# Bias rows of the category table written by VectorE, its last bank summed behind x0's turn, chunk 4 reordered, and squeeze sums in two operations

## What was changed

VectorE writes the table's two bias rows, 96 and 97, itself: row 96 is the rounded 1 + bias, row 97 is what is missing, with its sign turned, and the levels' matrix holds -1.0 in both columns of these rows where it had 1.0 in three. The matmuls of `mark` with the bias row are gone from `table_bank`. The table's last bank (1, 1) is summed after x0's turn. Around chunk 4 the order of the products and the chunk's steps is another. `field_sums` only sums the fields; the squeeze at a tile's end is one product over 2 x 5 weights, one reduction and one addition.

```diff
 # TensorE
 def table_bank(h, j):
-    mm(table_acc(h, j), mark[:, :], b0_row[0:1, at:at + w], start=True, stop=False)
     for k in range(2):
         ins = mm(table_acc(h, j), cate_cols[:, k, :], slots[TABLE + 2 * h + k][...],
-                 start=False, stop=(k == 1))
+                 start=(k == 0), stop=(k == 1))
 # unit(), first product of a half
-    pe.wait_ge(s_tbl, 2)
-    mm(accs[j], lev_t[:, t, :], table[:, ...], start=True, stop=False)
+    pe.wait_ge(s_tbl, 1)
+    mm(accs[j], lev_t[0:TOP + 2, t, :], table[:, ...], start=True, stop=False)
 # the order
 early(13)
+chunk_turn(4)
 early(14)
-chunk_turn(4)
+chunk_hidden(4)
 early(15)
-chunk_hidden(4)
 chunk_scores(4)
-for h, j in ((0, 0), (0, 1), (1, 0), (1, 1)):
+for h, j in ((0, 0), (0, 1), (1, 0)):
     table_bank(h, j)
 x0_turn(0, FIRST, FIRST)
+table_bank(1, 1)
 chunk_turn(FIRST)
 # ScalarE
 early_out(13)
+chunk_copy(4)
 early_out(14)
-chunk_copy(4)
 early_out(15)
 ...
 table_hi(0)
+x0_out(0)
 table_hi(1)
-x0_out(0)
 # VectorE, in the loop over chunks 0 to 4
+if n == 1:
+    table_bias()
 ...
 table_lo(0)
+x0_out(0)
 table_lo(1)
-x0_out(0)
+def table_bias():
+    of = table[TOP:TOP + 2, :]
+    v.done(nc.vector.tensor_copy(of, b0_row[:, :]))
+    v.wait()
+    v.done(nc.vector.scalar_tensor_tensor(
+        out=of, in0=f32(of), scalar=ident[TOP:TOP + 2, TOP + 1:TOP + 2], in1=b0_row[:, :],
+        op0=ALU.mult, op1=ALU.subtract))
 def field_sums(t):
-    v.done(nc.vector.tensor_reduce(z[:, t, :], fields_of(t), AX_X, ALU.add))
-    v.done(nc.vector.tensor_copy(pre[:, t, :], gate_w[:, Z_B1:Z_W2]))
-    for f in range(NV):
-        v.wait()
-        v.done(nc.vector.scalar_tensor_tensor(
-            out=pre[:, t, :], in0=gate_w[:, Z_W1 + f * SE:Z_W1 + (f + 1) * SE], scalar=z[:, t, f:f + 1],
-            in1=pre[:, t, :], op0=ALU.mult, op1=ALU.add))
+    v.done(nc.vector.tensor_reduce(z[:, t, 0:NV], fields_of(t), AX_X, ALU.add))
 # end_tile
-    v.done(nc.vector.scalar_tensor_tensor(
-        out=squeeze[:, :], in0=gate_w[:, Z_W1 + NV * SE:Z_B1], scalar=z_hist[:, 0:1],
-        in1=pre[:, t, :], op0=ALU.mult, op1=ALU.add))
+    v.done(nc.vector.tensor_tensor(z_by_w[:, :, :], gate_w[:, Z_W1:Z_B1].rearrange("p (f i) -> p i f", i=SE),
+                                   z[:, t, :].unsqueeze(1).broadcast_to([P, SE, NF]), ALU.mult))
+    v.wait()
+    v.done(nc.vector.tensor_reduce(squeeze[:, :], z_by_w[:, :, :], AX_X, ALU.add))
+    v.wait()
+    v.done(nc.vector.tensor_tensor(squeeze[:, :], squeeze[:, :], gate_w[:, Z_B1:Z_W2], ALU.add))
```

More of the change, by code:

```diff
@@ L35 @@
 LOW = 32
+TOP = 96
 INS = ['r_item_emb_d128', 'r_item_id', 'r_likes_level', 'r_views_level', 'r_item_seq',
@@ L209, in build @@
             mm_rows = r.put("mm_rows", [P, D])
-            mark = r.put("mark", [1, P])
             levels_p = r.put("levels_p", [P, 2, NT], I32)
@@ L256, in build @@
             r.fill("fill_x2_lo", 4 * TILE)
-            b0_row = x0b[1][0:1, :]
+            b0_row = x0b[1][TOP:TOP + 2, :]
         with ExitStack() as stack:
@@ L324, in build @@
         b_rows = sb("b_rows", [LOW + 1, N1 + N2], F32R)
-        table = sb("table", [P, TD], F32R)
+        table = sb("table", [TOP + 2, TD], F32R)
         one_hot_b = sb("one_hot_b", [P, NT, 2, 3, LV])
@@ L332, in build @@
         gate_w = sb("gate_w", [P, NZ])
-        z = sb("z", [P, NT, NV])
-        pre = sb("pre", [P, NT, SE])
-        z_hist = sb("z_hist", [P, 1])
+        z = sb("z", [P, NT, NF])
+        z_by_w = sb("z_by_w", [P, SE, NF])
         squeeze = sb("squeeze", [P, SE])
@@ L449, in build @@
         SMALL, LATE = [], []
-        MARK = 2 * LV
         def marks(x):
@@ L577, in _ @@
                 late(b_in[p:p + 1, N1:N1 + N2], row('L0_rec_b2'))
-            late(b0_row[:, :], a['L0_rec_cross_bias'][0:1, :])
+            late(b0_row[:, :], a['L0_rec_cross_bias'][0:1, :].broadcast_to([2, TD]))
             late(iota_row[:, :], iota_in.rearrange("l a -> a l").broadcast_to([P, LV]))
@@ L740, in table_hi @@
                 act.wait_ge(s_tab, h + 1)
-                nc.scalar.copy(table[:, h * SLOT:h * SLOT + HALF_N[h]],
-                               (pA, pH)[h][:, 0:HALF_N[h]]).then_inc(s_tbh, 1)
+                nc.scalar.copy(table[0:TOP, h * SLOT:h * SLOT + HALF_N[h]],
+                               (pA, pH)[h][0:TOP, 0:HALF_N[h]]).then_inc(s_tbh, 1)
             def x0_fields(t):
@@ L970, in _ @@
             dve.wait_ge(s_late, 16 * len(LATE))
-            v.done(nc.vector.memset(mark[:, :], 0.0))
             v.done(nc.vector.memset(cate_cols[:, :, :], 0.0))
             v.done(nc.vector.memset(low_rows[:, :], 0.0))
-            v.wait()
+            v.done(nc.vector.tensor_scalar(b0_row[:, :], b0_row[:, :], 1.0, None, ALU.add))
+            v.wait(1)
             v.done(nc.vector.memset(low_rows[LOW:2 * LOW, :], -1.0))
-            v.done(nc.vector.tensor_scalar(b0_row[:, :], b0_row[:, :], 1.0, None, ALU.add))
-            v.done(nc.vector.memset(marks(mark[:, :])[:, :, MARK:MARK + 1], 1.0))
             for j in range(2):
@@ L1071, in end_tile @@
                 v.wait()
-                v.done(nc.vector.tensor_reduce(z_hist[:, :], hist[:, t % 2, 0, :], AX_X, ALU.add))
+                v.done(nc.vector.tensor_reduce(z[:, t, NV:NF], hist[:, t % 2, 0, :], AX_X, ALU.add))
                 v.wait()
-                v.done(nc.vector.scalar_tensor_tensor(
-                    out=squeeze[:, :], in0=gate_w[:, Z_W1 + NV * SE:Z_B1], scalar=z_hist[:, 0:1],
-                    in1=pre[:, t, :], op0=ALU.mult, op1=ALU.add))
+                v.done(nc.vector.tensor_tensor(z_by_w[:, :, :], gate_w[:, Z_W1:Z_B1].rearrange("p (f i) -> p i f", i=SE),
[4 more added lines that the diff above has]
+                v.done(nc.vector.tensor_tensor(squeeze[:, :], squeeze[:, :], gate_w[:, Z_B1:Z_W2], ALU.add))
                 v.wait()
@@ L1119, in table_lo @@
                 dve.wait_ge(s_tbh, h + 1)
-                part_of = table[:, h * SLOT:h * SLOT + HALF_N[h]]
+                part_of = table[0:TOP, h * SLOT:h * SLOT + HALF_N[h]]
                 nc.vector.scalar_tensor_tensor(
-                    out=part_of, in0=f32(part_of), scalar=low_rows[:, 0:1],
-                    in1=(pA, pH)[h][:, 0:HALF_N[h]], op0=ALU.mult, op1=ALU.add).then_inc(s_tbl, 1)
+                    out=part_of, in0=f32(part_of), scalar=low_rows[0:TOP, 0:1],
+                    in1=(pA, pH)[h][0:TOP, 0:HALF_N[h]], op0=ALU.mult, op1=ALU.add).then_inc(s_tbl, 1)
             def mix(i):
@@ L1215, in constants @@
                 for i in range(2):
-                    v.done(nc.vector.memset(marks(lev_b[:, i, :])[:, :, MARK:MARK + 1], 1.0))
+                    v.done(nc.vector.memset(lev_b[:, i, TOP:TOP + 2], -1.0))
                 v.wait(2)
@@ L1515, in table_bank @@
                     pe.wait_ge(s_ah, FIRST)
-                w, at = acc_width(2 * h + j), (2 * h + j) * BANK
-                mm(table_acc(h, j), mark[:, :], b0_row[0:1, at:at + w], start=True, stop=False)
+                w = acc_width(2 * h + j)
                 for k in range(2):
@@ L1570, in unit @@
                         at = (2 * h + j) * BANK
-                        mm(accs[j], lev_t[:, t, :], table[:, at:at + acc_width(2 * h + j)], start=True, stop=False)
+                        mm(accs[j], lev_t[0:TOP + 2, t, :], table[:, at:at + acc_width(2 * h + j)], start=True, stop=False)
                 if u < SPLIT:
```

## The program it belongs to

```python
scores  = where(item_seq == 0, -1e9, relu(x @ aw1 + ab1) @ aw2 + ab2)
hist    = einsum('bs,bsd->bd', softmax(scores), seq_emb)
sparse  = stack([like_feat, view_feat, item_id_feat, item_img_feat, hist], axis=1)   # (512, 5, 128)
z       = mean(sparse, axis=-1)
w       = sigmoid(relu(z @ se_w1 + se_b1) @ se_w2 + se_b2)                           # squeeze: 5 -> 2 -> 5
se      = sparse * w[:, :, None]
dnn_in  = concatenate([se, bilinear products of se], axis=1)                         # x0, 1920 columns
xc = dnn_in
for i in range(2):
    xc = dnn_in * (xc @ cross_K[i] + cross_bias[i]) + xc
# then two layers with layer norm and gelu, and a sigmoid
```

## Baseline

| | before |
|---|---|
| time, median of 3 | 560.39 us |
| time of the profiled execution | 560.44 us |
| its span | 558.6 us |
| PE busy | 525.0 us (94%) |
| DVE busy | 333.5 us (60%) |
| ACT busy | 165.7 us (30%) |
| POOL busy | 204.6 us (37%) |
| chain that ended last | PE 73%, DVE 19%, ACT 3%, issue 3%, DMA 1% |

### Profiler output for the unedited kernel

How to read it: one execution, slowest core, us unless ns; L and a number is a source line. 1 busy time by engine, 2 the same in 40 slices (tenths; PEclk the granted TensorE clock), 3 DMA queues, 4 the chain that set the end, 5 groups by cost and what they waited for, 6 DMA issues and landing times.

```text
span 558.6 us, 6581 instructions
## 1 busy us (share of the span) xinstructions
PE 525.0 (94%) x2382; PEld 356.8 (64%) x2382; DVE 333.5 (60%) x765; ACT 165.7 (30%) x234; POOL 204.6 (37%) x219
## 2 busy tenths in 40 slices
PE   3799999899899999999999889999999999999997
PEld 2446543555455555555555677788888888888885
DVE  2445567357778888786596998535436345352235
ACT  2254532313122221232214765313123122121314
POOL 6777777777777777777000000000000000000011
PEclk9999997999899999999999999999999999999999
DMA  4774569765477776876647986542342432313000
GB/s 127 264 291 157 198 215 351 270 214 167 147 266 212 253 215 194 272 232 207 229 142 279 369 285 185 150 130 70 96 116 72 118 95 71 114 56 114 0 1 1
DMA packets 61887, 97.00 MB, mean 174 GB/s; under 512 B 9479, under 2 KB 40262, under 8 KB 61855
## 3 DMA queue, kind: packets, MB, share of 16 engines
q1 hardware_dynamic: 55327, 83.20, 45.6%
q0 software_dynamic: 6528, 13.38, 8.5%
HBM read 88.69 MB, written 7.87 MB: 173 GB/s over the span
## 4 chain that ended last, share of the span: by engine, by line
PE 73%; DVE 19%; ACT 3%; issue 3%; DMA 1%; SPq 0%; POOL 0%; POOLq 0%; DVEq 0%; ACTq 0%
PE pA L1684 9%; PE pA L1685 9%; PE pA L1686 9%; PE pA L1575 9%; PE pH L1427 6%; PE pA L1465 4%; DVE hist L1035 4%; DVE p_t L998 3%; PE pH L1575 2%; PE pT L1407 2%; PE pM L1444 2%; PE pT L1726 2%; PE pT L1728 2%; PE pT L1727 2%; DVE k_split L984 2%
## 5 line engine op out<-in xcount | busy, mean ns | idle before, releaser
L665 POOL DMA_INDIRECT seq<-in_L_rec_item_table,idx x200 | 195.5, 978 | 61.0 <-issue 61.0
L675 POOL TENSOR_TENSOR spread<-spread,minus_half 128x1 f32<-128x1 f32 x8 | 4.4, 552 | 283.9 <-DVE spread L1346 283.9
L1575 PE MATMUL pA<-k_slot,x0T 128*128 128x512 f32 x220 | 97.2, 581 | 0.0
L1684 PE MATMUL pA<-x,w_hi 128*128 128x512 f32 x225 | 88.0, 391 | 0.0
L1686 PE MATMUL pA<-x,w_lo 128*128 128x512 f32 x225 | 87.6, 389 | 0.0
L1685 PE MATMUL pA<-x,w_hi 128*128 128x512 f32 x225 | 87.6, 389 | 0.0
L809 ACT CAST w_hi<-w_raw 128x1920 fp32r<-128x1920 f32 (+1 forms) x19 | 32.8, 1724 | 126.2 <-PE pA L1686 106.8
L1575 PEld LDWEIGHTS pA<-k_slot,x0T 128*128 128x128 f32 x220 | 40.2, 193 | 37.1 <-issue 34.7
L1195 DVE SCALAR_TENSOR_TENSOR xf<-pA,vec,x0T 128x512 f32<-128x512 f32 x15 | 11.3, 750 | 76.1 <-PE pA L1686 76.1
L1035 DVE SCALAR_TENSOR_TENSOR hist<-seq,exps,hist 128x128 f32<-128x128 f32 x200 | 54.4, 344 | 0.7
L984 DVE TENSOR_TENSOR w_lo<-w_raw,w_hi 128x1920 fp32r<-128x1920 f32 (+1 forms) x19 | 38.9, 2047 | 19.9 <-ACT w_hi L809 19.9
(11 more groups left out here) (229 smaller groups left out, 727.8 us busy)
## 6 DMA issues: line engine op xcount, KB each, us to landing
k_slot<-in_L_rec_cross_K SPq DMA_DIRECT2D x48, 512.0 KB, 5.2
k_slot<-in_L_rec_cross_K SPq DMA_DIRECT2D x48, 448.0 KB, 4.3
w_raw<-in_L_rec_cross_K SPq DMA_DIRECT2D x14, 960.0 KB, 5.6
early_rows<-k_slot SPq DMA_DIRECT2D x8, 512.0 KB, 3.1
w_raw<-in_L_rec_w SPq DMA_DIRECT2D x5, 768.0 KB, 4.5
early_rows<-k_slot SPq DMA_DIRECT2D x8, 448.0 KB, 2.8
seq<-in_L_rec_item_table,idx POOLq DMA_INDIRECT x200
mix_rows<-early_rows SPq DMA_DIRECT2D x6, 512.0 KB
```

The lines of the kernel that those rows point to most:

```text
L665: nc.gpsimd.indirect_dma_start(seq[n % RING][:, q, :], None, items, bass.IndirectOffsetOnAxis(ap=idx[:, t, s0 + q:s0 + q + 1], axis=0))\
L1575: ins = mm(accs[j], x0T[:, t, k, :], slots[slot_of(u)][:, j * BANK:j * BANK + acc_width(2 * h + j)], start=False, stop=(k == KT - 1))
L1684: mm(acc, hi, x1[:, :, 0, k, :], start=(k == 0), stop=False)
```

## A guess before measuring

TensorE was taken to set the pace around the change, and GpSimd's back-to-back gathers to fix chunk 16's landing. Gain 0 to 4 us, given back 0 to 4, so 560.4 us, range 559.1 to 563.2.

## On the chip

Run time went up by 0.68%.

The changed kernel takes 565.09 us (median of 4 runs, 564.51 to 565.33) against 560.62 us for the kernel before on the same chip (560.31 to 560.97). The ratio is 1.0068, with a 95% interval of 1.0048 to 1.0089. It is 4.5 us slower, where 560.4 us was forecast.

What follows compares the result with a forecast made beforehand.

Steps and rivals of the forecast that it cites:

- GpSimd issues gathers back to back, whatever the others do: Gathers up to chunk 16: issue unaffected by other engines, chunk 16's last one at 225.71 us, so little gain reaches the end.
- that landing does not move: Chunk 16's rows, awaited by TensorE until 232.77 us: landing stays, so earlier gains become longer wait; up to 1.03 us loss absorbed.
- the work behind it is the same: Behind chunk 16's landing: TensorE's work unchanged, so the 0 to 4 us gained before is given back.
- The table's bias matmuls left: Around the table: four pairs of bias matmuls, 4.94 us, go; with chunk 4's new order an estimated 5.2 us less at chunk 5.
- chunk 4's new order: At chunk 4: the new order fills TensorE's wait for its relu and takes about 1.7 us more off.
- put 1.7 us on the chain: Between chunk 2's product and relu: VectorE's bias passes, 3 to 4 us against 1.40 us idle, add about 1.7 us.
- idle some 4 us ahead of x0's turn: Ahead of x0's turn: TensorE idles some 4 us, after which its clock may fall, costing 2 to 3 us.
- The gain left at chunk 5: At chunk 5: after the two costs, TensorE is 0 to 4 us earlier.
- Shorter field sums: Field sums: being shorter, they may add some to the 0 to 4 us shift at chunk 5; no size given.
- given back at the gathers: At chunk 16's wait for rows: the 0 to 4 us gained before is given back as longer waiting.
- the clock falling at chunk 16: At chunk 16: TensorE's 2 to 4 us wait drops its clock, costing about 3 us, 563.5 us; no chance of its own.

## Review

### Why the prediction was wrong

**The main cause.** VectorE's two new passes over the bias rows, 1.16 and 2.22 us, have their inputs in SBUF and held up the two gathers that GpSimd issued beneath them: 1.70 and 2.65 us instead of 0.95 each. GpSimd issues its 200 gathers without a pause, so there was nothing in which to make the 2.45 us up; chunk 16's last gather started 2.73 us later, and its rows landed 2.13 us later. TensorE, which the rest of the change had made 1.8 us earlier here, waited 4.92 us for them instead of 1.03, and its granted clock fell from 1.00 to 0.50, which made the way to chunk 17 2.65 us longer. The two terms, 2.13 and 2.65 us, are the 4.7 us of the spans. With ScalarE writing the rows and the wait filled with idle turns of the identity, the ratio to the kernel before was 1.0000 (0.9985 to 1.0014) instead of 1.0068 (1.0048 to 1.0089); with either edit alone it was 1.0036. It was not VectorE's time as such: with VectorE kept busy nearly as long by products that read PSUM, the two gathers stayed at 0.95 us and the kernel took 562.56 us, where the changed kernel took 564.36 us beside it. The clock's term is shown by itself; that the late landing follows from the two held gathers, and from them alone, is in part argued (see "What stays open").

**The step that failed** is "GpSimd issues gathers back to back, whatever the others do", and with it "that landing does not move" and "the work behind it is the same". It is right that they go back to back, and just for that a hold-up of two gathers can last. It is wrong that nothing the others do reaches them, and what follows from it failed too: the rows landed 2.13 us later, and the work from chunk 16 to 17 took 2.65 us longer at half the clock. The rows of the kernel before could have shown that gathers are held up. Of its 200 gathers seven took 1.4 to 1.7 us. Three of them ran beneath L1129, a VectorE pass of 1.0 to 1.3 us with two inputs in SBUF (at 138.18, 173.15 and 210.45 us), for instance

```profile
138.18 1.28 DVE L1129 SCALAR_TENSOR_TENSOR mix_rows<-mix_rows,gate 128x1024 f32<-128x1024 f32 x1
...
138.81 1.47 POOL L665 DMA_INDIRECT seq<-in_L_rec_item_table,idx  x1 [0.30 <-issue]
```

and the other four beneath VectorE instructions that read SBUF too: L968 and L976 with one input and, twice, L1104 with two. The passes were priced for TensorE's chain only.

**What the forecast had right.** The table's bias matmuls left (4.94 us before), and chunk 4's new order was to take off 1.7 us: from chunk 3's turn to the end of chunk 4's scores it took 18.2 instead of 19.8 us. The passes were to take 3 to 4 us and put 1.7 us on the chain: they took 3.38, and chunk 3's turn came 0.56 us later though TensorE had been 1.0 us ahead at chunk 2's turn, so 1.56. TensorE was to idle some 4 us ahead of x0's turn and lose its clock: it idled 5.17 us, and 12 turns took 2.82 us instead of 1.47. The gain left at chunk 5 was to be 0 to 4 us: 2.5. Shorter field sums "may add some": from there to chunk 16 TensorE gained 2.8 us more, waits for rows left out, and no run says by what. And all of it was to be given back at the gathers, which it was: chunks 10, 11, 15 and 16 waited 8.5 us for their rows, against 1.03 us before.

**What was mis-sized.** The forecast named the clock falling at chunk 16 as the strongest way to a slower kernel, for about 3 us; it cost 2.65, so the price was right. But the sum held it at nothing, and its likelihood was too low. It was worked out from a wait of 2 to 4 us; the wait was 4.92, as the landing came 2.13 us later and TensorE 1.76 us earlier than before. Filling this wait alone, with the landing where it was (the turn at 234.97 us), took the ratio from 1.0068 to 1.0036 (1.0013 to 1.0059) and the distance to the next turn from 13.74 to 11.03 us. The range ended at 563.2 us, under the 563.5 us that the forecast itself gave for a fallen clock, and held no term for the gathers at all.

**What stays open.** Chunk 16's rows land 6.46 us behind the start of their last gather in the changed kernel, 4.88 us in the kernel with the PSUM products and 7.06 us in the kernel before. So the landing does not simply follow the gather: with the PSUM products the last gather started 2.23 us later than in the kernel before, and the rows landed at the same time (232.82 against 232.77 us). Loads of the first matrix use the same DMA engines at that time and move with TensorE. How much of the 2.13 us is theirs was not tried. For the passes' share the medians speak: with the wait filled, taking the passes out took off another 1.5 us (562.68 to 561.18 us). The later gathers also differ by execution, as other VectorE instructions meet them: the 200 gathers took 195.5 us in the kernel before, 198.4 in the changed kernel, and 197.6 to 198.3 in the profiled executions without the passes.

### What to carry to other kernels

When one engine issues work without ever pausing and others wait for it late in the kernel, its list is the floor, and what delays one of its instructions can be paid at the end, however early and idle the place looks. Price a new VectorE pass on two sides: what it puts on the chain, and which GpSimd instructions run beneath it; prefer ScalarE or a PSUM input where a long pass would meet gathers. And a gain ahead of such a floor is not only lost: it lengthens a wait, and here the longer wait dropped TensorE's clock, so that an earlier arrival ended later.

### What the runs showed of the hardware

- A VectorE pass over only one or two partitions holds up GpSimd's gathers like a full one: 1x1920 columns made two gathers take 1.49 and 1.94 us, 2x1920 columns 1.70 and 2.65 us, where 0.95 is usual. Two passes over 2x1280 columns with the first input in PSUM (2.99 us) and a cast of 2x1920 columns on ScalarE (1.79 us) held none up.
- Where in the gather the pass met it set the delay. Gathers that started with the pass already running ended 0.82 or 0.83 us behind the pass's end, nearly a whole gather: the one of 2.65 us, and the 1.47 us one beneath L1129 in the kernel before. Those into which a one-input pass came 0.15 to 0.82 us after their start ended only 0.12 or 0.13 us behind it: the one of 1.70 us, and two in the kernel before (1.68 and 1.43 us, at 22.69 and 24.68 us).
- A cast (one input in SBUF) and a pass with two inputs in SBUF both held gathers up. The Trainium skill, "SBUF — State Buffer", section "Who interferes with whom", lets the second kind meet only GpSimd instructions that read SBUF. An indirect gather takes its indices from SBUF (the tile `idx`), and the one beneath the pass with two inputs was held up, to 2.65 us.
- Of two waits of TensorE for the same chunk, 1.36 us left the granted clock at 1.00 and 4.92 us brought it to 0.50; 36 turns of the identity in the wait kept it at 1.00.
